# VectorE's order within an edge step, and eight set-up operations moved to POOL, in a one-core graph attention layer

## The diff under test

Within an edge step, VectorE's keeping of the maximum, its reading for the next step and the addition of the earlier step's sums move ahead of the dot products and marks. In the last step of a trip the reading stays at the end, because the next step's number is loaded between. The waits that belong to the addition (`hTe_copied`, `r_copied`, `summed`) move with it. Seven set-up memsets of VectorE, and the column of ones in the row buffers, go to POOL.

```diff
@@ -421,6 +421,12 @@
                 pool.wait_ge(ident_set, 1)
                 pool.affine_select(out=ident[:], in_=ident[:], compare_op=ALU.not_equal, fill=1.0, base=0,
                                    pattern=[[-1, P]], channel_multiplier=1).then_inc(ident_set, 1)
+                pool.memset(ends_i, PAD_DST)
+                pool.memset(firsts_i, PAD_DST)
+                pool.memset(dst_b, PAD_DST)
+                pool.memset(src_i[:, FULL_G, :], 0)
+                pool.memset(ew_f[:, FULL_G, :], 0.0).then_inc(pads_set, 1)
+                pool.memset(acc[:, 0:FULL, D:D1], 0.0)
                 pool.iota(row_i, [[1, HEAD]], base=0, channel_multiplier=0)
                 pool.iota(below_i, [[0, 1]], base=0, channel_multiplier=P)
                 pool.iota(below_row_i, [[P, P]], base=0, channel_multiplier=0)
@@ -449,6 +455,8 @@
                     link += 4
                     pool.wait_ge(bias_link, link)
                 g.tensor_copy(onesb_rows, ones[:]).then_inc(biases_split, 1)
+                pool.wait_ge(biases_split, 1)
+                pool.memset(rows[:, :, :, D:D1], 1.0).then_inc(ones_set, 1)
 
                 pool.wait_ge(consts, 1)
                 g.tensor_copy(srow, row_i)
@@ -659,12 +667,6 @@
                 nc.vector.memset(q_bias3, 0.0)
                 nc.vector.memset(s_bias3, 0.0)
                 nc.vector.memset(acc[:, FULL:NB, :], 0.0).then_inc(x_zero, 1)
-                nc.vector.memset(acc[:, 0:FULL, D:D1], 0.0)
-                nc.vector.memset(ends_i, PAD_DST)
-                nc.vector.memset(firsts_i, PAD_DST)
-                nc.vector.memset(dst_b, PAD_DST)
-                nc.vector.memset(src_i[:, FULL_G, :], 0)
-                nc.vector.memset(ew_f[:, FULL_G, :], 0.0).then_inc(pads_set, 1)
                 nc.vector.memset(eps[:], EPS)
                 nc.vector.memset(ones[:], 1.0)
                 nc.vector.memset(onesb[:], 1.0)
@@ -838,9 +840,6 @@
                         nc.vector.tensor_scalar(free_row[0:1, 0:most], free_row[0:1, 0:most], float(S - 2), is_sorted[0:1, 0:1], ALU.add, ALU.mult).then_inc(plan, 1)
                         dve.wait_ge(plan, 13)
                         nc.vector.scalar_tensor_tensor(out=free_tab[0:1, :], in0=free_row[0:1, 0:most], scalar=2.0, in1=srow[0:1, 0:most], op0=ALU.add, op1=ALU.add).then_inc(plan_done, 1)
-                    if b == PLAN + 2:
-                        dve.wait_ge(biases_split, 1)
-                        nc.vector.memset(rows[:, :, :, D:D1], 1.0).then_inc(ones_set, 1)
                     if b == MARKED_AT:
                         mark_first_steps()
                 third_part(B - 3)
@@ -918,22 +917,25 @@
                         dve.wait_ge(max_read, step)
                         nc.vector.tensor_tensor_reduce(out=masked[:, k, :], in0=banks[4][:], in1=outside[:, k, :], scale=-1.0, scalar=old_max[:, k:k + 1],
                                                        op0=ALU.add, op1=ALU.min, accum_out=new_max).then_inc(masked_done, 1)
-                        edge_scores(step_at(regs[u + 2]), r, prepared, k, meanwhile)
                         here = block_at(u)
                         dve.wait_ge(masked_done, step)
                         nc.vector.tensor_scalar(neg_max[:, bass.ds(here, 1)], new_max, 0.0, None, ALU.add).then_inc(max_kept, 1)
+                        if not to_next:
+                            read_max(s + 1, 1 - k, block_at(u + 1))
+                        if steps == U and u in (2, 3):
+                            dve.wait_ge(hTe_copied, dve.to_reg((r * NW + i) * 2 + (u - 1)))
+                        if steps == U and u in (5, 6):
+                            dve.wait_ge(r_copied, dve.to_reg((r * NW + i) * 2 + (u - 2)))
+                        add_sums(s, u + 2, dve.snap(held[u], min_val=0, max_val=B) if u < 2 else blocks[u - 2])
+                        edge_scores(step_at(regs[u + 2]), r, prepared, k, meanwhile)
                         if to_next:
                             place[0] = place_of_mark(step_at(regs[u + 4 - U]))
                             blocks[u + 1] = block_of(dve, step_at(regs[u + 1 - U]))
                         blocks[u + 4] = place[0][2]
                         dve.wait_ge(outside_done, prepared)
                         mark(place[0], k)
-                        read_max(s + 1, 1 - k, block_at(u + 1))
-                        if steps == U and u in (2, 3):
-                            dve.wait_ge(hTe_copied, dve.to_reg((r * NW + i) * 2 + (u - 1)))
-                        if steps == U and u in (5, 6):
-                            dve.wait_ge(r_copied, dve.to_reg((r * NW + i) * 2 + (u - 2)))
-                        add_sums(s, u + 2, dve.snap(held[u], min_val=0, max_val=B) if u < 2 else blocks[u - 2])
+                        if to_next:
+                            read_max(s + 1, 1 - k, block_at(u + 1))
                     dve.reg_mov(held[0], dve.to_reg(blocks[steps - 2]))
                     dve.reg_mov(held[1], dve.to_reg(blocks[steps - 1]))
                     dve.reg_mov(steps_done, dve.to_reg(first + steps))
```

## The computation

```python
# x (6250, 256), src, dst (200000,) sorted by dst, edge_weight (200000,), weights 256 wide
h = relu(layernorm(x))
q, k, v = h @ wq + bq, h @ wk + bk, h @ wv + bv
scores = sum(q[dst] * k[src], -1) * 256 ** -0.5 + edge_weight * we + be
exp_s = exp(scores - segment_max(scores, dst)[dst])
attn = exp_s / max(segment_sum(exp_s, dst)[dst], 1e-12)
out = segment_sum(v[src] * attn[:, None], dst)
y = layer_norm(h + out + h @ ws + bs, g1, b1)
z = layer_norm(y + gelu(y @ w_ff1 + b_ff1) @ w_ff2 + b_ff2, g2, b2)
return x + z
```

## The kernel as it stood

| what | value |
|---|---|
| time, median of 3 runs | 3034.79 us (3033.66 to 3040.8) |
| the profiled execution: its time, its span | 3054.4 us, 3052.6 us |
| PE, DVE, ACT, POOL busy | 2433.0, 1750.5, 1151.6, 1633.3 us |
| first and last start of the kept maximum (line 924, 440 times) | 123.3 and 2792.4 us |
| TensorE's granted clock over the execution | 0.902 of full speed |
| VectorE's longest set-up memset, of `dst_b` (line 665) | 1.39 us, started at 2.09 us |
| first use of the loaded x on VectorE (line 684) | 9.25 us, after a wait for its transfer |

### Its profile

The page is one execution under the profiler, slowest core; times in us unless marked ns, Lnnn a source line. Parts: engine busy times, 40 slices in busy tenths (PEclk is TensorE's granted clock), DMA queues, the critical chain, the costliest instruction groups (busy, mean ns, idle before and its releaser), DMA issues. The chain is left out here.

```text
span 3052.6 us, 66602 instructions
## 1 busy us (share of the span) xinstructions
PE 2433.0 (80%) x15024; PEld 2009.1 (66%) x15025; DVE 1750.5 (57%) x7385; ACT 1151.6 (38%) x2601; POOL 1633.3 (54%) x1828
## 2 busy tenths in 40 slices
PE   7777787777777877787777888878877787879998
PEld 5566666566666666666666666666656666668897
DVE  7655555455555555555555555555555555557777
ACT  6433333333333333333333333333333333335666
POOL 5455655656555555545555555555555555451254
PEclk9988888888988888889898899999998998989999
DMA  7333333333333333333333333333323333233122
GB/s 240 98 107 108 107 108 101 109 100 109 96 104 104 101 102 100 103 95 102 96 101 101 101 106 100 101 98 106 103 91 101 98 94 98 85 99 102 53 82 66
DMA packets 148147, 311.29 MB, mean 102 GB/s; under 512 B 33566, under 2 KB 84625, under 8 KB 148104
## 3 DMA queue, kind: packets, MB, share of 16 engines
q0 software_dynamic: 75264, 205.62, 23.1%
q1 hardware_dynamic: 54718, 90.19, 9.0%
q10 hardware_dynamic: 18122, 14.96, 1.6%
HBM read 290.21 MB, written 20.43 MB: 102 GB/s over the span
## 5 line engine op out<-in xcount | busy, mean ns | idle before, releaser
L509 POOL DMA_INDIRECT work<-h_rows,idx x1536 | 1455.8, 948 | 1169.2 <-SPq L391 775.7
L1090 PE MATMUL bank<-work 128*128 x3528 | 1007.0, 411 | 172.1 <-ACT work L650 122.9
L1055 PE MATMUL bank<-q,onehot 128*128 x5316 | 749.4, 293 | 112.4 <-DVE norms L859 106.4
L1090 PEld LDWEIGHTS bank<-work 128*128 128x128 f32 x3528 | 655.6, 207 | 260.1 <-issue 191.6
L1055 PEld LDWEIGHTS bank<-q,onehot 128*128 128x128 bf16 x5316 | 551.0, 105 | 238.9 <-issue 89.6
L650 ACT COPY work<-bank 128x512 f32<-128x512 f32 x440 | 258.3, 587 | 1117.0 <-remote 645.9
L859 DVE SCALAR_TENSOR_TENSOR norms<-bank,work 128x257 bf16<-128x257 f32 x1326 | 504.2, 423 | 200.7 <-remote 154.5
L1061 PE MATMUL bank<-ident,mean 128*128 128x128 f32 x1764 | 294.8, 292 | 276.1 <-DVE mean L919 225.7
L859 DVE SCALAR_TENSOR_TENSOR work<-bank,work 128x257 bf16<-128x257 f32 x442 | 188.1, 426 | 478.7 <-remote 358.9
L1061 PEld LDWEIGHTS bank<-ident,mean 128*128 128x128 f32 x1764 | 211.0, 145 | 360.9 <-DVE mean L919 226.6
L919 DVE CUSTOM_DVE_ANT_0 work<-bank,work,mean 128x512 f32<-128x512 f32 x440 | 328.6, 747 | 118.5 <-remote 67.0
(11 more groups left out here) (200 smaller groups left out, 1720.0 us busy)
## 6 DMA issues: line engine op xcount, KB each, us to landing
dst_words<-dst_short SPq DMA_DIRECT2D x99, 512.0 KB
work<-h_rows,idx POOLq DMA_INDIRECT x1568
bias<-h_rows ACTq DMA_DIRECT2D x56, 128.0 KB
r_rows<-bias ACTq DMA_DIRECT2D x55, 128.0 KB
work<-r_rows SPq DMA_DIRECT2D x49, 128.0 KB, 2.5
h_rows<-acc SPq DMA_DIRECT2D x12, 512.0 KB, 6.6
work<-in_x SPq DMA_DIRECT2D x12, 512.0 KB, 3.9
out<-work SPq DMA_DIRECT2D x48, 128.0 KB, 1.8
```

The costliest lines, as they stand in the source:

```text
L509: pool.indirect_dma_start(rows[:, u, j, 0:D], None, h_rows, bass.IndirectOffsetOnAxis(idx[:, half, u * J + j:u * J + j + 1], 0)).then_inc( ...
L1055: last = nc.tensor.matmul(banks[j][:, 0:D1], onehot[:, k, j, :], q3[:, bass.ds(b, 1), c, 0:D1], start=(c == 0), stop=(c == 2))
L1090: last = nc.tensor.matmul(banks[6 + k][:, 0:D1], probs[k][:, j, :], rows[:, bass.ds(slot, 1), j, :], start=(j == 2), stop=(j == 1))
```

## Timing with the edit

Run time went up by 4.6%.

The changed kernel takes 3173.76 us (median of 8 runs, 3160.57 to 3184.45) against 3034.76 us before (8 runs, 3028.97 to 3040.8): a ratio of 1.0457, 95% interval 1.0435 to 1.0479. It is 139 us slower.

What follows compares the result with a forecast made beforehand. The prediction took most of the edge loop to be bound by the gathers. From 3034.76 us before, it expected about 20 us of a 141 us VectorE gain to reach the end: 3015 us, range 2950 to 3065 us.

Steps and rivals of the forecast that it cites:

- The addition's waits cost nothing: VectorE's edge steps: the addition's 188.0 us of waits now precede the dot products, but TensorE was expected to have work meanwhile.
- Most of the loop is bound by the gathers: Edge steps, 2669 us: the ring of gathers sets the pace; SyncE waits 1021.2 us for landings, which VectorE's order cannot move.
- A gain from work that falls into the landing waits: VectorE after a landing: next masking 0.77 us sooner, 183 times, 141 us; about a seventh, 20 us, reaches the end.
- The addition's waits were priced at 188.0 us: VectorE's addition of the earlier step's sums: its own waits, 188.0 us in all, would now stand ahead of the dot products.
- The strongest way to the other side: Waits for sums delay dot products, expansion and free slots: a quarter of 188 us added, 3080 us; slower by over 0.3%: 0.28.
- The set-up is off the path: Set-up moved to POOL: no cost expected, as the longest memset takes 1.39 us and VectorE waits for x until 9.25 us.

## Afterwards

### Why the prediction was wrong

The prediction said 3015 us, a little faster; the kernel took 3173.76 us. The main cause of the measured outcome: the addition of the sums brought its two waits, for TensorE's sums in every step and for ScalarE's copies in four of eight, in front of the dot products, so that the products, TensorE's expansion of the queries and the next sums start late. Shown: with nothing but these two waits placed ahead of the products in the kernel before, it is 3.6% slower (ratio 1.0363, 1.0316 to 1.0409), against 4.6% for the change (1.0457, 1.0435 to 1.0479). Alone the copies' waits cost 1.9% (1.0139 to 1.0245) and the sums' wait 1.5% (1.0098 to 1.0204). The steps of the prediction, one by one:

- **The addition's waits cost nothing, as TensorE has its spreading, sums and turning to do meanwhile.** This is the step that failed. TensorE does that work while VectorE waits, and is then done: its idle time ahead of the expansion rose from 112.4 to 566.9 us, 520.0 us of it ended by the dot products. Before, a ring ran from the products to the expansion and on to the next products. The expansion comes ahead of the step's last sums in TensorE's order, and those sums are what the next addition waits for; so with the addition ahead of the products the sums and the addition lie in this ring as well. One turn of it took 5.06 us where it could be followed, and of 439 distances between neighbouring additions none was under 4.2 us, where before 78 were under 4 us. Steps without the early addition relieve it: with the addition early in only the four steps with copies, the loss was 2.1% (1.015 to 1.0268), early in only the other four 0.6% (1.0034 to 1.0088).
- **Most of the loop is bound by the gathers, so the margin is large.** This premise failed too, by a misread row. SyncE's 1021.2 us marked `remote` on line 391 were taken for waits for landings. Line 391 waits for TensorE's sums, so all of its 1904.6 us before (1021.2 and 883.4 us) are waits for sums, and 2172.2 us after; for landings SyncE waited 2.5 us in all. VectorE's products waited 7.6 us for landings, of 678.0 us in all. So the gathers left no margin in which the change could hide: the loop went at the pace of the work on the gathered rows, and what lengthened its ring showed in the time.
- **A gain from work that falls into the landing waits.** It was put at 20 us, from 183 waits of SyncE that were for sums. A landing ended only 7 of VectorE's waits at the products; nearly all the rest were for TensorE's expansion. With the keeping and the reading of the maximum moved ahead of the products alone, the ratio was 0.998 (0.9951 to 1.0009): no gain that shows.
- **The addition's waits were priced at 188.0 us.** That was their length at the old place, behind products and marks. At the new place the idle time ahead of the addition is 799.8 us. Most of this isn't new: the products' own waits fell from 678.0 to 114.4 us, as the addition now sits out the expansion for them. But an event that the products and marks used to cover is now waited for in full. With only the copies' waits moved ahead of the products, 704.3 us of VectorE's idle time ended with the copies, against 24.8 us before. In ScalarE's own order such a copy stands behind the two exponentials of the step and the preparing of the marks, which took 0.30, 0.71 and 0.62 us in one step after the change.
- **The strongest way to the other side was named rightly and sized wrongly.** The prediction had it that the wait for the sums holds back the products, the expansion and the freeing of slots. It took a quarter of 188 us for this, 47 us, which gave 3080 us, left out the copies' waits as a cost of their own, and gave the whole direction 28 chances in 100. The loss was 139 us.
- **The set-up is off the path.** This held as far as the trace shows: the first kept maximum came at 126.0 us instead of 123.3 us, 2.7 us of the 130.5 us by which the profiled executions differ. Moving the set-up wasn't run by itself.

Could the waits for the copies be left behind when the addition moves? The turned h and the projected rows lie in columns 258 to 385 of the same two PSUM banks whose first 257 columns hold the sums. The Trainium skill, "PSUM — Partial Sum Buffer", section "PSUM bank collisions raise a hardware error", says that two engines must not access one bank in the same 32 partitions at once, reads against reads included, and that accesses are to be guarded by bank and not by address. By that rule the waits have to go with the addition; no run here shows a collision, since the waits keep the engines apart in all of them.

VectorE executes its operations in the order in which they are written: at 1512.87 us the addition ended a wait of 4.22 us for a copy, and the products started only behind it, at 1513.60 us. The Trainium skill, "PSUM — Partial Sum Buffer", section "Engine vs sequencer instructions", says that VectorE's queue is strictly first in, first out; the trace agrees, by these 4.22 us.

What stays open: the last 0.9% between the two waits alone (1.0363) and the whole change (1.0457). Their intervals don't touch, but the two ratios were measured apart, beside a kernel before of 3085.82 us and of 3034.76 us, so part of the 0.9% may lie there. The addition itself takes 0.48 us and the products start 0.25 us after it, in the ring of every step; that this makes the 0.9% was not measured by itself.

### What to carry to other kernels

When an operation moves ahead in an in-order engine, price its waits at the new place: ask when each event comes, counted from the operation it will now follow, and who waits for what stands behind it. Above all look whether the move closes or lengthens a ring, here sums, addition, products, expansion, sums. Before calling a loop bound by transfers, read in the code what each wait is for: a wait counts for a landing only where its line waits for one. Work moved into a wait is worth nothing if it brings waits of its own that stand ahead of what another engine needs.

### What the runs showed of the hardware that was not expected

TensorE's granted clock was higher in the slower kernel, 0.945 against 0.902, though it was busy for 75% of the span and not 80%. Its waits in the edge steps were more, but shorter: the longest one listed fell from 8.0 to 5.3 us. That this raised the clock wasn't run by itself. What a long pause costs shows before, where a half of a step's sums took 1.03 us, and 2.08 us behind a pause of 6.02 us:

```profile
1513.34 1.03 PE L1090 MATMUL bank<-work 128*128 x4
...
1520.83 2.08 PE L1090 MATMUL bank<-work 128*128 x4 [6.02 <-ACT work L650]
```

The granted clock was 1.00 from 1500 to 1520 us and 0.50 from 1520.2 to 1527 us: the lower of its two levels, 1.2 against 2.4 GHz. For the same 15024 matmuls TensorE was busy 41.1 us less after the change, and lost more in waits.

The event of a matmul can come long after its recorded end. In the same pause before, ScalarE's copy on line 650 waits for nothing but the turning of the probabilities on line 1084, which the record ends at 1512.18 us; the copy could start 7.9 us later:

```profile
1511.58 0.60 PE L1084 MATMUL bank<-ident,work 128*128 128x128 f32 x4
1520.09 0.59 ACT L650 COPY work<-bank 128x512 f32<-128x512 f32 x1 [8.71 <-remote]
```

So the sums after the pause, which stand there as released by ScalarE, waited in the end for TensorE's own event. What held it back, the matmul or its event, the runs don't show; of ScalarE's waits on line 650, 645.9 us before and 322.7 us after (line 658 there) are of this kind.
